# Relative-position attention with a routed feed-forward layer: row stores and skewed reads issued in turn, w1 loaded in two halves, the second normalisation made by GpSimd, all five orders rewritten

## The chip, the cores and the metric

One Trainium2 chip, 8 cores, the same program on each, with one eighth of the batch on each core and no exchange between them. The metric is the device time in microseconds of the slowest core. A TensorE matmul of float32 is issued as two instructions in the profile, so the counts of float32 matmuls there are twice those in the code.

## The reference

The input x has 64 sequences of 64 tokens and 128 features, with a context of the same shape.

```
a   = layernorm(x)
q   = a @ w_q ; k = ctx @ w_k ; v = ctx @ w_v          16 heads of 8
ac  = (q + b_u) @ k^T
bd  = left_shift((q + b_v) @ (pe @ w_p)^T)             row i of it is shifted by i
P   = softmax((ac + bd) / sqrt(8), masked)
x   = x + (P @ v) @ w_o
a2  = layernorm(x)
e*  = argmax(a2 @ Wg + bg)                             8 experts, one per token
x   = x + (gelu(a2 @ W1[e*] + b1[e*]) @ W2[e*] + b2[e*])
```

## The kernel before, in words

A core has 8 sequences of 64 tokens, which are 4 tiles of 128 tokens (n = 0 to 3). The attention scores are made in 8 units (u = 0 to 7): a unit is one tile and one half of the heads, 128 rows by 512 columns. The feed-forward layer has 8 chunks (`CHUNKS`), each one tile and four of the eight experts, and computes all experts for all tokens; a bias matmul ("pick") adds minus 2^100 where an expert was not chosen, so that gelu gives zero there.

The order of work on each engine is a list written out by hand (`PE_ORDER`, `DVE_ORDER`, `ACT_ORDER`, `POOL_ORDER`, `SP_ORDER`). Each engine walks through its own list in order and waits on semaphores for its operands and for its PSUM banks. So a waiting item holds all that stands behind it in its list. SP's list issues DMAs.

The stages, with the names in the lists:

- SP first issues x in three pieces (tile 0, tile 1, tiles 2 and 3; L213), then `k_in` (w_k and the transposed context, 320 KB), the mask, `lt` and `b12`, and after them w1 whole (512 KB, item `load 0`, L222). ScalarE issues `fr` and `po`.
- First normalisation in three groups (tile 0, tile 1, tiles 2 and 3): VectorE `stats1` (L369 to L374), GpSimd `root1` (L255), VectorE `ln1` (L378), TensorE `xT` (L483), ScalarE `xTe`, TensorE `q` (L494), ScalarE `qv` and `qu`. `pos` and VectorE `pblk` (L383) make the position matrix, `k` (L498) and ScalarE `kblk` the keys, `v` (L504) and `val` the values.
- `G u` (L516) multiplies queries by positions, VectorE `gm u` (L388) masks the result into `g_sb`. `G u` reuses the PSUM banks of `G u-2` and waits for its `gm`.
- The shift of rows is made through DRAM. SP `store u` (L228) writes `g_sb[u]` to `g_dram` (264 KB) once `gm u` is done. SP `shift u` (L236) waits until that store has landed and then issues two reads of 128 KB with a row pitch that is one element short, into `bd[u]`.
- `S u` (L531 the mask, L538 the scores) waits for its bank, for u = 0 and 1 until `gm 6` and `gm 7` are done, later until `add u-2` is done. VectorE `add u` (L406) adds `bd[u]` and takes the row maximum, eight instructions a unit; it waits for both reads of `shift u`. GpSimd `sub u` (L295) subtracts the maximum, ScalarE `exp`, TensorE `T u` (L553) transposes, ScalarE `pT`.
- For each tile TensorE `PV` (L566, L572), VectorE `rden`, `att`, TensorE `proj` (L578), VectorE `x1` (L418), `bn2`, `aggr2` (L422 to L427), GpSimd `root2` (L300), VectorE `ln2` (L430), TensorE `x2T` (L583), ScalarE `x2e`, TensorE `gate` (L586), VectorE `top`, `key` (L439), `first`, `oh`, TensorE `ohT`, ScalarE `ohe`.
- For each chunk TensorE `U` (L603, with w1), `pick` (L614), ScalarE `gelu`, TensorE `Y` (L628, with w2), and for each tile VectorE `y` (L453) and SP's store of the output (L239).
- `x2T`, `gate` and `ohT` share one PSUM bank and wait for each other's readers.
- `warm` (L467), `fill6` (L471) and `fill7` (L475) are matmuls on zeros whose result nobody reads; the number behind them is how many.

The lines that the change touches are the five lists, `UNITS` and `CHUNKS`, the SP block L219 to L236, the branch `ln2` at L428 to L431 and the wait on w1 in `U`.

Of the kernel before, what the change touches and what calls it, by code (L numbers as in the profile page):

```python
# [39 lines left out]
UNITS = [(0, 1), (1, 2), (2, 3), (3, 4), (4, 5), (5, 6), (6, 7), (7, 8)]  # L40
PE_ORDER = [
# [6 lines left out]
    ("x2T", 1), ("pick", 0), ("pick", 1), ("proj", 2), ("gate", 1), ("U", 2), ("PV", 3), ("U", 3), ("ohT", 1),  # L48
# [649 lines left out]
```

## Time and profile before

| | us |
|---|---|
| two runs | 63.09 and 64.42, median 63.75 |
| profiled execution, its own time | 63.38 |
| its span, from the first to the last instruction, slowest core (core 0) | 61.6 |
| spans of the eight cores | 61.6, 60.3, 60.2, 59.9, 61.0, 60.8, 59.9, 61.4 |

The profiled execution lies 1.78 us above its span, and 0.37 us below the median. The mean granted TensorE clock is 1.000 on every core. On core 0 TensorE is busy for 55.4 us, VectorE for 33.2 us, ScalarE for 24.8 us and GpSimd for 23.8 us of the 61.6 us. Busy TensorE includes the matmuls on zeros.

### The profile page before, as it was taken

Reading aid. Unit: us, or ns where it says so; the run is one execution under the profiler, and the core shown is the slowest. Engines: PE = TensorE matmul, PEld = TensorE weight load, DVE = VectorE, ACT = ScalarE, POOL = GpSimd, SP = SyncE. Lnnn points to the kernel's source line nnn. Section 1 sums busy time; section 2 is a strip of 40 time slices with the busy share of each in tenths; the row PEclk is TensorE's granted clock in tenths of the full one; section 3 lists DMA queues with packets and bytes.
Section 4 is the critical chain, followed back from the end, with each engine's and each line's share of the span. In section 5 each row is a group of like instructions: output and inputs, shape, how many; then the busy total and the mean of one; then the engine's idle time right before and its main releaser. Section 6 shows DMA issues by size and latency. Waiting matters only on the chain.

```text
span 61.6 us, 1727 instructions; the slowest of 8 cores (59.9 to 61.6 us)
## 1 busy us (share of the span) xinstructions
PE 55.4 (90%) x618; PEld 38.6 (63%) x618; DVE 33.2 (54%) x207; ACT 24.8 (40%) x50; POOL 23.8 (39%) x37
## 2 busy tenths in 40 slices
PE   3999209999999999999999989999999999999950
PEld 1245106554463235647457469989899999999930
DVE  0072088782839687406996999985764810500110
ACT  0901204819643044552442077239948014044300
POOL 6963048888990647610095154600300300000000
PEclk9999999999999999999999999999999999999999
DMA  0786890459997977877960000000000010020101
GB/s 0 212 136 120 270 312 32 148 203 354 146 209 261 293 247 160 266 220 112 217 277 21 0 5 11 5 0 0 11 0 0 0 43 0 0 53 0 33 10 43
DMA packets 4696, 6.82 MB, mean 111 GB/s; under 512 B 752, under 2 KB 2256, under 8 KB 4688
## 3 DMA queue, kind: packets, MB, share of 16 engines
q1 hardware_dynamic: 4400, 6.45, 38.4%
q10 hardware_dynamic: 288, 0.27, 1.4%
q8 instruction: 5, 0.08, 0.5%
q14 instruction: 3, 0.02, 0.1%
HBM read 4.29 MB, written 2.42 MB: 109 GB/s over the span
## 4 chain that ended last, share of the span: by engine, by line
PE 80%; DMA 10%; DVE 3%; ACT 1%; SPq 1%; issue 1%
PE ps L603 13%; PE ps L628 12%; DMA x_in<-in_x 10%; PE ps L538 8%; PE ps L553 7%; PE ps L471 6%; PE ps L516 6%; PE ps L566 4%; PE ps L467 4%; PE ps L475 3%; PE ps L614 3%; PE ps L572 3%; PE ps L531 3%; PE ps L504 2%; PE ps L498 1%; SPq L213 1%
## 5 line engine op out<-in xcount | busy, mean ns | idle before, releaser
L295 POOL TENSOR_TENSOR sc<-sc,top_s 128x512 f32<-128x512 f32 x8 | 8.3, 1043 | 11.5 <-DVE top_s L406 11.5
L406 DVE CUSTOM_DVE_ANT_0 sc<-ps,bd 128x64 f32<-128x64 f32 x64 | 10.0, 220 | 1.0 <-PE ps L538 0.5
L603 PE MATMUL ps<-x2T,w 128*128 128x128 f32 x64 | 9.0, 283 | 0.0
L628 PE MATMUL ps<-w,hm 128*128 128x128 f32 x64 | 8.6, 280 | 0.0
L467 PE MATMUL ps<-warm 128*128 128x512 bf16 x23 | 7.6, 464 | 1.0 <-POOL warm L244 1.0
L603 PEld LDWEIGHTS ps<-x2T,w 128*128 128x128 f32 x64 | 7.8, 192 | 0.2
L628 PEld LDWEIGHTS ps<-w,hm 128*128 128x128 f32 x64 | 7.8, 192 | 0.0
L388 DVE TENSOR_TENSOR g_sb<-ps,po 128x512 f32<-128x512 f32 x8 | 5.3, 689 | 3.4 <-PE ps L516 3.4
L343 ACT ACTIVATE sc<-sc 128x512 f32<-128x512 f32 x8 | 5.0, 625 | 5.1 <-POOL sc L295 5.1
L346 ACT ACTIVATE probT<-ps 128x512 f32<-128x512 f32 x8 | 4.7, 597 | 4.9 <-PE ps L553 4.9
L410 DVE RECIPROCAL rden<-ps 128x128 f32<-128x128 f32 x4 | 3.8, 956 | 3.6 <-PE ps L572 3.5
L467 PEld LDWEIGHTS ps<-warm 128*128 128x128 bf16 x23 | 2.4, 117 | 4.9 <-issue 3.1
L406 DVE DVE_READ_ACCUMULATOR2_ANT top_s<- 128x1 f32 x64 | 5.3, 83 | 0.2 <-issue 0.2
L300 POOL TENSOR_TENSOR rstd<-vare,mhalf 128x1 f32<-128x1 f32 x4 | 2.2, 551 | 8.2 <-DVE vare L427 8.1
L538 PE MATMUL ps<-kblk,qu 32*64 32x256 f32 x64 | 5.3, 400 | 0.0
L357 ACT ACTIVATE hm<-ps 128x512 f32<-128x512 f32 x8 | 4.7, 596 | 1.2 <-PE ps L614 1.2
L553 PE MATMUL ps<-fr,sc 128*128 128x128 f32 x32 | 4.9, 280 | 0.1
L471 PE MATMUL ps<-warm 128*128 128x512 bf16 x16 | 4.5, 383 | 0.0
L553 PEld LDWEIGHTS ps<-fr,sc 128*128 128x128 f32 x32 | 3.6, 140 | 1.3 <-issue 0.8
L369 DVE BATCH_NORM_STATS2 stats<-x_in 128x6 f32<-128x128 f32 x4 | 1.1, 290 | 5.8 <-DMA x_in<-in_x 5.8
L516 PE MATMUL ps<-pblk,qv 32*128 32x256 f32 x32 | 4.1, 424 | 0.0
L453 DVE TENSOR_TENSOR y<-ps,x 128x128 f32<-128x128 f32 x4 | 1.1, 287 | 5.3 <-PE ps L630 5.3
(84 smaller groups left out, 82.8 us busy)
## 6 DMA issues: line engine op xcount, KB each, us to landing
shifted_rows<-g_sb SPq DMA_DIRECT2D x8, 264.0 KB, 3.2
bd<-shifted_rows SPq DMA_DIRECT2D x16, 128.0 KB, 3.6
w<-in_w SPq DMA_DIRECT2D x2, 512.0 KB, 6.0
k_in<-in_kin SPq DMA_DIRECT2D x1, 320.0 KB, 6.5
out<-y SPq DMA_DIRECT2D x4, 64.0 KB, 1.5
lt<-in_late SPq DMA_DIRECT2D x1, 176.0 KB, 6.1
fr<-in_front ACTq DMA_DIRECT2D x1, 131.0 KB, 2.7
x_in<-in_x SPq DMA_DIRECT2D x2, 64.0 KB, 2.6
```

The costliest lines, as they stand in the source:

```text
L295: pool.tensor_tensor(sc[:, u, :, :], sc[:, u, :, :], top_s[:, u, :].unsqueeze(2).broadcast_to([128, HU, T]), ALU.subtract)\
L343: act.activation(sc[:, u, :, :], sc[:, u, :, :], ACT.Exp, scale=SCALE).then_inc(S["prob"], 1)
L346: act.activation(probT[:, u, :, :], turn_ps[u % 2].rearrange("p (q t) -> p q t", q=4), ACT.Copy)\
L388: dve.tensor_tensor(g_sb[:, u, 0:W].rearrange("p (g h c) -> p g h c", g=2, h=HG), g_ps[u % 2].rearrange("p g (h c) -> p g h c", h=HG), rea ...
L406: dve.tensor_tensor_reduce(sc[:, u, h, :], bank[:, at:at + T], bd[:, u, T * h:T * h + T], 1.0, -3.0e38, ALU.add, ALU.max, top_s[:, u, h:h ...
L467: pe.matmul(warm_ps, warm[:], warm[:].unsqueeze(1).broadcast_to([128, 4, 128]), start=True, stop=True)
L471: pe.matmul(ps[:, 6, :], warm[:], warm[:].unsqueeze(1).broadcast_to([128, 4, 128]), start=True, stop=True)
L516: last = pe.matmul(ps[:, g, 0:W // 2], qv[rows, 128 * t:128 * t + 128], pblk[rows, :, :].rearrange("p h c -> p (h c)"), start=True, stop=True)
L538: last = pe.matmul(ps[64 * bp:64 * bp + 64, g, 0:W // 2], qu[rows, T * b:T * b + T], kblk[rows, b, :, :].rearrange("p h j -> p (h j)"), st ...
L553: last = pe.transpose(turn_ps[u % 2][:, 128 * q:128 * q + 128], flat[:, 128 * q:128 * q + 128], ident)
L603: pe.matmul(hid_ps[n % 4][:, at:at + cols], w1[:, e * D:(e + 1) * D], x2T[:, t0:t1, :].rearrange("k t c -> k (t c)"), start=(e == e0), sto ...
L628: pe.matmul(y_ps[t % 2], hm[:, t, e, :], w2[:, e * D:(e + 1) * D], start=(e == 0), stop=False)
```

## The change

SP now issues stores and shifts in turn, after three stores ahead. w1 comes in two halves by expert; the first half is issued where the whole was, the second and w2 at the end, behind a wait for the last shift. The second chunk is now tile 1 with the first four experts, and the third is tile 0 with the last four, so `U 0` and `U 1` need the first half of w1 only. `ln2` moves from VectorE to GpSimd with the same operation. All lists are rewritten.

In `PE_ORDER` the matmuls on zeros stand as follows. Before: 13 ahead of `xT 0`, 10 between it and `S 0` (1, 1, 2, 3, 3), then 16 `fill6` and 9 `fill7`, 48 in all. After: 12, then 15 (2, 2, 1, 1, 3, 3, 3), then 19 `fill6` and 6 `fill7`, 52 in all.

```diff
 PE_ORDER = [
-    ("warm", 13), ("xT", 0), ("pos", 0), ("warm", 1), ("q", 0), ("xT", 1), ("G", 0), ("G", 1), ("warm", 1),
-    ("q", 1), ("k", 0), ("xT", 2), ("G", 2), ("G", 3), ("warm", 2), ("q", 2), ("warm", 3), ("G", 4), ("G", 5),
-    ("warm", 3), ("G", 6), ("v", 0), ("G", 7), ("S", 0), ("fill6", 2), ("S", 1), ("fill6", 5), ("S", 2),
-    ("fill6", 3), ("S", 3), ("fill6", 1), ("T", 0), ("fill6", 3), ("T", 1), ("S", 4), ("fill6", 2), ("PV", 0),
-    ("T", 2), ("fill7", 5), ("proj", 0), ("S", 5), ("T", 3), ("fill7", 4), ("PV", 1), ("S", 6), ("S", 7), ("T", 4),
-    ("x2T", 0), ("proj", 1), ("gate", 0), ("T", 5), ("U", 0), ("PV", 2), ("U", 1), ("T", 6), ("ohT", 0), ("T", 7),
-    ("x2T", 1), ("pick", 0), ("pick", 1), ("proj", 2), ("gate", 1), ("U", 2), ("PV", 3), ("U", 3), ("ohT", 1),
...
+    ("warm", 11), ("warm", 1), ("xT", 0), ("pos", 0), ("warm", 2), ("q", 0), ("xT", 1), ("warm", 2), ("G", 0),
+    ("warm", 1), ("q", 1), ("G", 1), ("warm", 1), ("k", 0), ("G", 2), ("G", 3), ("xT", 2), ("warm", 3), ("q", 2),
+    ("warm", 3), ("G", 4), ("G", 5), ("warm", 3), ("G", 6), ("v", 0), ("G", 7), ("S", 0), ("fill6", 2), ("S", 1),
+    ("fill6", 4), ("S", 2), ("fill6", 9), ("T", 0), ("S", 3), ("fill6", 2), ("T", 1), ("S", 4), ("fill6", 2),
+    ("PV", 0), ("T", 2), ("fill7", 5), ("proj", 0), ("fill7", 1), ("T", 3), ("S", 5), ("S", 6), ("PV", 1), ("T", 4),
+    ("S", 7), ("x2T", 0), ("gate", 0), ("T", 5), ("proj", 1), ("U", 0), ("PV", 2), ("T", 6), ("ohT", 0), ("T", 7),
+    ("x2T", 1), ("pick", 0), ("proj", 2), ("gate", 1), ("U", 1), ("U", 2), ("PV", 3), ("ohT", 1), ("U", 3),
...
 DVE_ORDER = [
-    ("stats1", 0), ("stats1", 1), ("ln1", 0), ("stats1", 2), ("pblk", 0), ("ln1", 1), ("ln1", 2), ("gm", 0),
-    ("any", 0), ("gm", 1), ("gm", 2), ("gm", 3), ("gm", 4), ("gm", 5), ("gm", 6), ("gm", 7), ("add", 0), ("add", 1),
-    ("add", 2), ("add", 3), ("rden", 0), ("att", 0), ("add", 4), ("x1", 0), ("bn2", 0), ("aggr2", 0), ("add", 5),
-    ("rden", 1), ("ln2", 0), ("att", 1), ("add", 6), ("x1", 1), ("bn2", 1), ("aggr2", 1), ("add", 7), ("top", 0),
...
+    ("stats1", 0), ("stats1", 1), ("ln1", 0), ("ln1", 1), ("pblk", 0), ("stats1", 2), ("gm", 0), ("gm", 1),
+    ("ln1", 2), ("gm", 2), ("gm", 3), ("gm", 4), ("gm", 5), ("gm", 6), ("any", 0), ("gm", 7), ("add", 0),
+    ("add", 1), ("add", 2), ("add", 3), ("rden", 0), ("att", 0), ("add", 4), ("x1", 0), ("bn2", 0), ("aggr2", 0),
+    ("add", 5), ("rden", 1), ("add", 6), ("att", 1), ("add", 7), ("x1", 1), ("top", 0), ("bn2", 1), ("key", 0),
+    ("aggr2", 1), ("first", 0), ("oh", 0), ("rden", 2), ("att", 2), ("top", 1), ("x1", 2), ("key", 1), ("first", 1),
...
 POOL_ORDER = [
     ("root1", 0), ("root1", 1), ("root1", 2), ("mask", 0), ("bias", 0), ("block", 0), ("sub", 0), ("sub", 1),
-    ("sub", 2), ("sub", 3), ("sub", 4), ("root2", 0), ("sub", 5), ("sub", 6), ("root2", 1), ("sub", 7),
-    ("root2", 2), ("root2", 3),
+    ("sub", 2), ("sub", 3), ("sub", 4), ("root2", 0), ("ln2", 0), ("sub", 5), ("sub", 6), ("sub", 7), ("root2", 1),
+    ("ln2", 1), ("root2", 2), ("ln2", 2), ("root2", 3), ("ln2", 3),
 SP_ORDER = [
-    ("load", 0), ("store", 0), ("store", 1), ("store", 2), ("store", 3), ("shift", 0), ("shift", 1), ("shift", 2),
-    ("store", 4), ("store", 5), ("shift", 3), ("store", 6), ("shift", 4), ("store", 7), ("shift", 5), ("shift", 6),
-    ("shift", 7), ("load", 1),
+    ("load", 0), ("store", 0), ("store", 1), ("store", 2), ("shift", 0), ("store", 3), ("shift", 1), ("store", 4),
+    ("shift", 2), ("store", 5), ("shift", 3), ("store", 6), ("shift", 4), ("store", 7), ("shift", 5), ("shift", 6),
+    ("shift", 7), ("load", 1), ("load", 2),
-CHUNKS = ((0, 1, 0, 4), (0, 1, 4, 8), (1, 2, 0, 4), (1, 2, 4, 8), (2, 3, 0, 4), (2, 3, 4, 8), (3, 4, 0, 4), (3, 4, 4, 8))
+CHUNKS = ((0, 1, 0, 4), (1, 2, 0, 4), (0, 1, 4, 8), (1, 2, 4, 8), (2, 3, 0, 4), (2, 3, 4, 8), (3, 4, 0, 4), (3, 4, 4, 8))
...
+                    if n:
+                        sp.wait_ge(S[f"bd{len(READS) - 1}"], 32)
+                    half = slice(E * D // 2 * n, E * D // 2 * (n + 1))
+                    if n < 2:
+                        sp.dma_start(w1[:, half], w1_in[:, half]).then_inc(S[f"w1_in{n}"], 16)
+                    else:
+                        sp.dma_start(w2[:], w2_in).then_inc(S["w2_in"], 16)
...
+                elif what == "ln2":
+                    pool.wait_ge(S["rstd2"], n + 1)
+                    pool.wait_ge(S["mv2"], n + 1)
+                    pool.wait_ge(S["x1"], n + 1)
+                    pool.tensor_scalar(xn2[:, n, :], x1[:, n, :], mv2[:, n, 0:1], rstd2[:, n:n + 1],
+                                      ALU.subtract, ALU.mult).then_inc(S["xn2"], 1)
...
-                    pe.wait_ge(S["w1_in"], 16)
+                    pe.wait_ge(S[f"w1_in{e0 // 4}"], 16)
```

ScalarE's list changes too: `qu 0` goes ahead of `xTe 1`, `kblk 1` ahead of `qv 2`, and the copies and gelus of the second half are interleaved anew (gelu 2 behind ohe 2).

## Rows read from the trace of the kernel before

**Rows 1.** The chain that ended last, core 0: start, length, engine and line.
```profile
1.64 5.90 DMA x_in<-in_x
...
10.64 0.86 PE ps L498 x2
...
11.72 1.08 PE ps L516 x8
...
15.14 0.75 PE ps L467 x3
...
18.34 0.22 PE ps L531 x2
...
59.26 0.07 PE ps L630
```

**Rows 2.** Spans and granted clock of three cores.
```profile
core 0: 61.6 us, clock 1.000
...
core 3: 59.9 us, clock 1.000
core 4: 61.0 us, clock 1.000
```

**Rows 3.** Timeline of core 0, VectorE: start, length, engine, operation, idle before.
```profile
7.56 0.49 DVE L369 BATCH_NORM_STATS2 stats<-x_in 128x6 f32<-128x128 f32 x2 [2.58 <-DMA x_in<-in_x]
...
8.73 0.34 DVE L378 TENSOR_SCALAR xn<-x_in,mv,rstd 128x128 f32<-128x128 f32 x1
...
10.13 0.69 DVE L388 TENSOR_TENSOR g_sb<-ps,po 128x512 f32<-128x512 f32 x1 [0.25 <-PE ps L516]
```

**Rows 4.** Timeline of core 3, TensorE: xT 0, G 0, G 4 with G 5, S 0.
```profile
5.91 0.27 PE L483 MATMUL ps<-fr,xn 128*128 128x128 f32 x1
...
7.49 0.81 PE L516 MATMUL ps<-pblk,qv 32*128 32x256 f32 x8
...
12.59 0.80 PE L516 MATMUL ps<-pblk,qv 32*128 32x256 f32 x8
...
16.52 0.28 PE L531 MATMUL ps<-mask_neg,query_of 64*128 64x256 bf16 x2
```

**Rows 5.** Waits of core 4: us in total, times, longest.
```profile
DVE sc L406 <- DMA bd<-shifted_rows: 1.7, 1, 1.7
```

**Rows 6.** DMA issues of core 0: KB each, median us from issue to landing.
```profile
shifted_rows<-g_sb SPq DMA_DIRECT2D x8, 264.0 KB, 3.2
bd<-shifted_rows SPq DMA_DIRECT2D x16, 128.0 KB, 3.6
...
k_in<-in_kin SPq DMA_DIRECT2D x1, 320.0 KB, 6.5
```

**Rows 7.** Timeline of core 0, SP's issues: the last three shifts.
```profile
23.78 4.43 SPq L236 DMA_DIRECT2D bd<-shifted_rows  x6
```

**Rows 8.** Groups by line and shape, core 0: busy, mean ns of one, idle before.
```profile
L406 DVE CUSTOM_DVE_ANT_0 sc<-ps,bd 128x64 f32<-128x64 f32 x64 | 10.0, 220 | 1.0 <-PE ps L538 0.5 <-DMA bd<-shifted_rows 0.2
...
L287 POOL TENSOR_SCALAR pick<-lt 32x1024 bf16<-32x1024 f32 x1 | 2.8, 2778 | 0.2 <-POOL b_parts L282 0.2
...
L300 POOL TENSOR_TENSOR rstd<-vare,mhalf 128x1 f32<-128x1 f32 x4 | 2.2, 551 | 8.2 <-DVE vare L427 8.1
...
L430 DVE TENSOR_SCALAR xn<-x,mv,rstd 128x128 f32<-128x128 f32 x4 | 1.3, 318 | 0.3 <-POOL rstd L300 0.3
...
L260 POOL TENSOR_SCALAR mask_neg<-mask_f 128x64 bf16<-128x64 f32 x1 | 0.5, 452 | 0.1
```

**Rows 9.** Timeline of core 0: x1 1 and its variance, then sub 7 beside key 0.
```profile
35.99 0.35 DVE L418 SCALAR_TENSOR_TENSOR x<-ps,any_key,x_in 128x128 f32<-128x128 f32 x1
...
36.92 0.15 DVE L427 TENSOR_SCALAR vare<-mv 128x1 f32<-128x1 f32 x1
...
38.56 1.04 POOL L295 TENSOR_TENSOR sc<-sc,top_s 128x512 f32<-128x512 f32 x1 [0.85 <-DVE top_s L406]
38.64 0.98 DVE L439 SCALAR_TENSOR_TENSOR key<-logit,top,lt 128x8 f32<-128x8 f32 x1
```

More of the change, by code:

```diff
@@ L37 @@
 L_WV, L_ONES, L_WO, L_WG, L_ORDER, L_OTHERS, L_BG, L_END = 0, 128, 192, 320, 328, 336, 344, 352
[L40 removed]
 PE_ORDER = [
[6 rows of a table removed]
[L48 removed]
[3 rows of a table removed]
+    ("warm", 11), ("warm", 1), ("xT", 0), ("pos", 0), ("warm", 2), ("q", 0), ("xT", 1), ("warm", 2), ("G", 0),
[6 rows of a table added]
+    ("x2T", 2), ("pick", 1), ("Y", 0), ("gate", 2), ("proj", 3), ("pick", 2), ("pick", 3), ("U", 4), ("Y", 1),
@@ L52 @@
+    ("ohT", 2), ("U", 5), ("x2T", 3), ("pick", 4), ("Y", 2), ("gate", 3), ("U", 6), ("pick", 5), ("U", 7),
+    ("ohT", 3), ("Y", 3), ("Y", 4), ("pick", 6), ("Y", 5), ("pick", 7), ("Y", 6), ("Y", 7),
 ]
 DVE_ORDER = [
-    ("stats1", 0), ("stats1", 1), ("ln1", 0), ("stats1", 2), ("pblk", 0), ("ln1", 1), ("ln1", 2), ("gm", 0),
-    ("any", 0), ("gm", 1), ("gm", 2), ("gm", 3), ("gm", 4), ("gm", 5), ("gm", 6), ("gm", 7), ("add", 0), ("add", 1),
-    ("add", 2), ("add", 3), ("rden", 0), ("att", 0), ("add", 4), ("x1", 0), ("bn2", 0), ("aggr2", 0), ("add", 5),
@@ L57 @@
-    ("rden", 1), ("ln2", 0), ("att", 1), ("add", 6), ("x1", 1), ("bn2", 1), ("aggr2", 1), ("add", 7), ("top", 0),
-    ("key", 0), ("first", 0), ("ln2", 1), ("oh", 0), ("rden", 2), ("att", 2), ("x1", 2), ("top", 1), ("bn2", 2),
[3 rows of a table removed]
+    ("stats1", 0), ("stats1", 1), ("ln1", 0), ("ln1", 1), ("pblk", 0), ("stats1", 2), ("gm", 0), ("gm", 1),
+    ("ln1", 2), ("gm", 2), ("gm", 3), ("gm", 4), ("gm", 5), ("gm", 6), ("any", 0), ("gm", 7), ("add", 0),
+    ("add", 1), ("add", 2), ("add", 3), ("rden", 0), ("att", 0), ("add", 4), ("x1", 0), ("bn2", 0), ("aggr2", 0),
@@ L62 @@
+    ("add", 5), ("rden", 1), ("add", 6), ("att", 1), ("add", 7), ("x1", 1), ("top", 0), ("bn2", 1), ("key", 0),
+    ("aggr2", 1), ("first", 0), ("oh", 0), ("rden", 2), ("att", 2), ("top", 1), ("x1", 2), ("key", 1), ("first", 1),
+    ("oh", 1), ("bn2", 2), ("aggr2", 2), ("rden", 3), ("att", 3), ("top", 2), ("x1", 3), ("key", 2), ("bn2", 3),
+    ("aggr2", 3), ("first", 2), ("oh", 2), ("y", 0), ("top", 3), ("key", 3), ("first", 3), ("oh", 3), ("y", 1),
+    ("y", 2), ("y", 3),
 ]
 ACT_ORDER = [
-    ("xTe", 0), ("qv", 0), ("xTe", 1), ("qu", 0), ("qu", 1), ("qv", 1), ("kblk", 0), ("xTe", 2), ("qv", 2),
@@ L196, in xattn_moe_kernel @@
         warm_ps = ps[:, 7, :]
-        names = """front posn k_in late mask_in b12_in w1_in w2_in out
+        names = """front posn k_in late mask_in b12_in w1_in0 w1_in1 w2_in out
             warm zero_val zero_g zero_oh mhalf mask_f mask_neg query_of ident_h any
@@ L220, in _ @@
                 if what == "load":
-                    dst, src, done = ((w1, w1_in, "w1_in"), (w2, w2_in, "w2_in"))[n]
-                    sp.dma_start(dst[:], src).then_inc(S[done], 16)
+                    if n:
[5 more added lines that the diff above has]
+                        sp.dma_start(w2[:], w2_in).then_inc(S["w2_in"], 16)
                     continue
-                first, last = UNITS[n]
                 if what == "store":
-                    sp.wait_ge(S["gm"], last)
+                    sp.wait_ge(S["gm"], n + 1)
                     sp.wait_ge(S["zero_g"], 1)
-                    sp.dma_start(g_dram[first:last].rearrange("u p c -> p u c"), g_sb[:, first:last, :])\
-                      .then_inc(S[f"g_out{first}"], 16)
+                    sp.dma_start(g_dram[n], g_sb[:, n, :]).then_inc(S[f"g_out{n}"], 16)
                 elif what == "shift":
-                    sp.wait_ge(S[f"g_out{first}"], 16)
+                    first, last = READS[n]
+                    for u in range(first, last):
+                        sp.wait_ge(S[f"g_out{u}"], 16)
                     for bp in range(2):
@@ L235, in _ @@
                                        [[GROW - 1, T], [128 * GROW, last - first], [1, W]])
-                        sp.dma_start(bd[64 * bp:64 * bp + 64, first:last, :], skew).then_inc(S[f"bd{first}"], 16)
+                        sp.dma_start(bd[64 * bp:64 * bp + 64, first:last, :], skew).then_inc(S[f"bd{n}"], 16)
             for n in range(NT):
@@ L401, in _ @@
                     dve.wait_ge(S["S_ps"], u + 1)
-                    group = [a for a, b in UNITS if a <= u < b][0]
+                    group = [g for g, (a, b) in enumerate(READS) if a <= u < b][0]
                     dve.wait_ge(S[f"bd{group}"], 32)
@@ L427, in _ @@
                     dve.tensor_scalar(vare2[:, n:n + 1], mv2[:, n, 1:2], EPS, None, ALU.add).then_inc(S["vare2"], 1)
-                elif what == "ln2":
-                    dve.wait_ge(S["rstd2"], n + 1)
-                    dve.tensor_scalar(xn2[:, n, :], x1[:, n, :], mv2[:, n, 0:1], rstd2[:, n:n + 1],
-                                      ALU.subtract, ALU.mult).then_inc(S["xn2"], 1)
                 elif what == "top":
```

10 lines of the change are left out of this document (6 added, 4 removed), and 6 rows, old and new, of tables (DVE_ORDER, PE_ORDER).

## The prediction

> **What bounds the kernel now.** I read the chain of waits of the slowest core first. It has one long piece that is not TensorE: the third piece of x, issued at 1.64 us, which lands 5.90 us later, at 7.54 us [rows 1]. From about 9.1 us to 59.33 us the chain is TensorE almost alone, one list item behind the other, `S 0` at 18.34 us and the last matmul ending at 59.26 + 0.07 = 59.33 us. So on core 0 two numbers make the time: when TensorE gets to `S 0`, and the 40.99 us from there to the last matmul. Behind that come 61.6 - 59.33 = 2.27 us for the last `y` and its store, and 1.78 us outside the span.
>
> The second view is the table of cores, because the metric is the slowest one. Core 0 spans 61.6 us, core 3 only 59.9 us, core 4 lies between with 61.0 us, all with granted clock 1.000 [rows 2]. The timelines say why. On core 0 VectorE stands for 2.58 us until the third piece of x is there, because `stats1 2` stands ahead of `pblk` and `ln1 1` in its list; only then come `ln1 1` at 8.73 us and `gm 0` at 10.13 us [rows 3]. On core 3 that piece came early: `xT 0` is at 5.91 us, `G 0` at 7.49, `G 4` at 12.59 and `S 0` at 16.52 us [rows 4], 1.82 us ahead of core 0, and its span is 1.7 us shorter. Core 4 starts early too, but its VectorE waits 1.7 us for shifted rows [rows 5], and it ends late by another way. So there are two troubles: a late piece of x on some cores, late shifted rows on others.
>
> **The front, cores where x is late.** In the new VectorE list `ln1 1` and `pblk` come ahead of `stats1 2`. Both can run at about 5.3 to 6.1 us, as their inputs (tile 1, `pos`) are there before 6 us. So `G 0` no longer waits for the third piece. VectorE meets `stats1 2` at 7.56 us and is done with it at 8.47 us (its two statistics, two aggregates and one add end where `pblk` and `ln1 1` start now, near 8.4 to 8.5). Then come `gm 0` and `gm 1`, 0.69 us each [rows 3], to 9.9 us, and `ln1 2`, about 0.6 us, to 10.5 us. TensorE needs that for `xT 2`. Does it wait there? That depends on TensorE's own list, which I add up on the core without the late piece.
>
> **The front, TensorE's list.** One warm matmul fewer stands ahead of `xT 0`. A warm costs 0.75 / 3 = 0.25 us [rows 1], so `xT 0` moves on core 3 from 5.91 to 5.66 us. From `xT 0` to `G 0` it was 7.49 - 5.91 = 1.58 us [rows 4]; three more warms stand there, 0.75 us if nothing hides them, nothing if ScalarE's copies of `xT 0` and `q 0` cover them. Bounds 1.58 and 2.33 us; I take 1.75, since `G 0` waits for both copies anyway: `G 0` at 7.4 us. From `G 0` to `G 4` it was 12.59 - 7.49 = 5.10 us. The same real items stand there after the change (G 0 to G 3, q 1, q 2, k, xT 2), with 8 warms where there were 6: 5.10 + 0.50 = 5.60 us, so `G 4` at 13.0 us. From `G 4` to `S 0` the list is unchanged, 16.52 - 12.59 = 3.93 us: `S 0` at 16.95 us. On core 0, with an earlier `xT 0`, it is some 0.3 us less.
>
> Two waits could break this sum. `xT 2` stands 1.1 + 0.86 us and a few warms behind `G 1`: two G cost 1.08 us, k costs 0.86 us [rows 1]. That puts it near 10.8 us on core 0 against `ln1 2` ready at 10.5 us: 0.3 us to spare. And `k` is now reached about 1.8 us after `G 0` starts (two G, one q, two warms), near 8.8 us, while `k_in`, issued at 2.1 us, lands 6.5 us later [rows 6], at 8.6 us. Before, `k` ran at 10.64 us [rows 1], 2 us after its input. So the cover shrinks from 2.0 to 0.2 us. Halving the early w1 takes 256 KB out of the queue behind `k_in`; I count it as nothing, bounds 0 and 1 us of gain in its landing.
>
> So all cores would reach `S 0` at about 16.6 to 17.1 us. For core 0 that is 1.3 to 1.7 us earlier, for core 3 about 0.4 us later. The cores move together, and the best one pays.
>
> **Stores and shifts.** An issue costs SP some 0.6 us for a read, 4.43 / 6 = 0.74 us with its waits at the end of the old order [rows 7]. The last shift was issued until 28.21 us. In the new order a store waits behind a shift that waits for an older store: `shift 0` must wait 3.2 us [rows 6] for `store 0`, so `store 3` goes out some 1.5 us after its data is ready. But every shift finds its store landed or nearly so. Starting with `gm 0` at 8.7 to 9.2 us, I step through SP's list with 0.5 us for a store, 1.2 us for a shift and 3.2 to 4.2 us for the landing of a store: shift 0 is issued until 13 us, shift 1 until 15, shift 2 until 16.5, shift 3 until 18.5, shift 4 until 20, shift 7 until 25.5 us. With 3.6 us to land [rows 6], up to 5, the rows of unit 1 are there at 19 to 20 us and those of unit 7 at 29 to 31 us. Who needs them? `S 3` waits for `add 1`. In the new list nine fillers and `T 0` stand between `S 2` and `S 3`, so `S 3` comes near 23 us and `add 1` has some 2 us to spare. `add 7` is due near 35 us. So the 1.7 us wait of core 4 [rows 5], of which under 1 us reached TensorE, goes, and nothing takes its place. If the rows of unit 1 landed after 21.5 us instead, each us beyond costs one us.
>
> The second half of w1 and w2 now wait for the last shift, so they are issued near 30 us and land by about 36 us. `U 2` needs the half near 41 us and `Y 0` needs w2 near 44 us. Cost nothing; the cover is 5 us. The output stores behind them on SP's queue start near 50 us.
>
> **S 0 to the end.** The real items are the same, and the fillers are 19 + 6 = 25 where they were 16 + 9 = 25. So 40.99 us stays, plus new waits. I walked through the lists and found one: `x2T 1`. `add 6` now goes ahead of `att 1`, and `add 7` ahead of `x1 1`; each add costs 10.0 / 8 = 1.25 us [rows 8]. That brings `x1 1` to about 19.5 us behind `S 0`. From `x1 1` to its variance it was 36.92 + 0.15 - 35.99 = 1.08 us [rows 9]; `top 0` and `key 0` now stand in between, some 0.45 us. Then GpSimd: the root 0.55 us [rows 8] and `ln2`. The trace has no such `ln2` on GpSimd. VectorE takes 0.32 us [rows 8]. GpSimd's nearest rows are the same kind of instruction at 64 elements, 0.45 us, and at 1024, 2.78 us [rows 8]. The slope between them is 2.33 / 960 = 2.4 ns an element, so 128 elements give 0.61 us by estimate; bounds 0.45 and 2.78 us. I take 0.61, next to the row of 64 elements. Sum: 19.5 + 1.53 + 0.55 + 0.61 = 22.2 us behind `S 0`, and TensorE gets there at about 21.9: a wait of 0.3 us. Bounds: nothing and 0.7 us, the latter if `key 0` is held. For tiles 0, 2 and 3 the same sum leaves 0.9 us or more of cover, since TensorE has whole U or Y items ahead of `x2T`. What leaves VectorE, 4 x 0.32 us, is worth nothing by itself; it had idle time.
>
> One row shows that `key` can be held: `key 0` took 0.98 us, exactly beside a GpSimd `sub` of 1.04 us, and both ended at 39.6 us [rows 9]. After the change GpSimd has four more operations, at most 4 x 0.61 us in which such a VectorE instruction could be held, and only the one ahead of `x2T 1` lies near the path. The Trainium skill, "GPSIMD Engine Reference", section "Key points", states a rule that speaks against the move: GpSimd "shares its SBUF interfaces with VectorE", with contention for VectorE instructions in a two-port mode or with two SBUF inputs. By that rule the two engines lose to each other what the list gained; by the row the loss is one 0.7 us event, and the sum would go from 62.4 to 62.8 us.
>
> **The sum.** `S 0` 16.95 + 40.99 + 0.3 (x2T 1) = 58.24 us for the last matmul, + 2.27 = 60.5 us of span, + 1.78 = 62.3 us. Eight cores scatter, and the slowest counts: where tile 1 of x is late, `xT 0` is late by 0.1 to 0.3 us. I add 0.1: **62.4 us**. Against the profiled execution (63.38) that is 1.0 us less, against the median (63.75) 1.35 us or 2.1%. A change under 2% is about what a measurement of this kernel can't tell from none.
>
> **Rivals.** (a) A load becomes the bound of the front: `k` has 0.2 us of cover and `xT 2` 0.3 us. If `k_in` or the third piece of x lands 1 us later than in this trace on one core of eight, TensorE stands there and 0.8 us of the gain goes: 63.2 us. For it: landings on the eight cores differ by 2 us. Against it: core 0 was already the worst of eight, and less w1 is in the queue.
> (b) The rows come later, since each store now waits behind a shift: the bank wait at `S 2` or `S 3` costs 1 us, 63.4 us. Against it: the last shift is issued near 25.5 instead of 28.2 us.
> (c) It goes better. The warms ahead of `G 0` hide wholly and `x2T 1` does not wait: -0.2 - 0.3 - 0.2 (less scatter): 61.7 us.
> (d) Slower: `ln2` on GpSimd costs what the 1024-element row shows, 2.78 us, because its cost is per instruction with pointer scalars and not per element. Then `x2T 1` comes 2.2 us later, and `x2T 2` and `x2T 3` overrun their 0.9 us of cover by 1.3 us each: 62.4 + 2.2 + 2.6 = 67.2 us. It decides from about 2.1 us an operation on, where the waits sum to 2.7 us and the kernel is slower than 65.0. For it only that the form isn't in the trace; against it the 0.45 us row.
>
> **Chances.** Forecast 0.51 (its own range 61.9 to 63.0), (a) 0.18, (b) 0.08, (c) 0.17, (d) 0.06. Faster by over 2% means under 62.48 us: all of (c), 0.17, and 0.6 of the forecast, 0.31: 0.48. Slower means over 65.0 us: (d), 0.06. The rest, 0.46, lies within 2%. For the range I take 61.6 to 63.5 us: it reaches (c) on one side and (a) and (b) on the other and leaves (d) out.
>
> **What would show it.** The spans of the eight cores lie within 0.8 us, where they lay 1.7 us apart. `G 0` starts before 7.6 us on all cores, `gm 0` near 8.5 to 9.2, `S 0` near 17.0. VectorE shows no wait on bd that reaches TensorE, and SP's last shift is issued by 26 us. GpSimd's `ln2` shows about 0.6 us. From `S 0` to the last matmul it is 41.0 to 41.6 us. I am wrong if TensorE waits at `k` or `xT 2`, if it waits for over 0.7 us at any `x2T`, or if the granted clock falls below 1.000 somewhere.

## The result, and the profile after

The changed kernel takes 63.70 us (median of 11 runs, 63.54 to 63.92). The kernel before, run beside it, has a median of 64.33 us (10 runs, 63.09 to 65.35). In 34 of the 61 runs of the kernel before that stand beside the experiments, and in none of the changed kernel, one to three cores had a lower mean granted clock (0.947 or 0.973) and took longer; the ratio leaves such runs out, so it can lie above one although the median of all runs fell by 1.0%. It is 1.0092, with a 95% interval of 1.0068 to 1.0116. Of the kernel before only three of the ten runs can be in it (63.09, 63.09 and 63.24 us); the 25 that count beside the experiments have a median of 63.35 us, which would make it 1.0055. So the change makes the kernel 0.5 to 0.9% slower, where 2.1% faster was forecast: 62.4 us, with 63.5 us as the end of the range. The profiled execution took 63.81 us.

Four cores of the table of the changed kernel:

```profile
core 0: 61.6 us, clock 1.000
...
core 3: 60.8 us, clock 1.000
...
core 5: 60.6 us, clock 1.000
...
core 7: 61.9 us, clock 1.000
```

All spans but those of cores 3 and 5 lie between 61.0 and 61.9 us. Before they lay between 59.9 and 61.6 us [rows 2 for three of them]. The cores did move together (1.3 us apart, where it was 1.7 us and 0.8 us was forecast), but towards the slow end. Core 7 is now the slowest. Three pieces of its chain (start, length, engine, line, count):

```profile
0.98 5.30 PE ps L474 x12
...
12.26 0.65 PE ps L474 x3
...
57.64 1.91 PE ps L635 x16
```

The chain begins with the 12 warms, where that of the slowest core before began with the third piece of x [rows 1]. The twelve take 5.30 us, 0.44 us each. Three warms at 12.26 us take 0.65 us, 0.22 us each. The same instruction costs half as much at 12 us, while the granted clock is shown as 1.00 throughout. The chain ends with `Y`, 57.64 + 1.91 = 59.55 us, and its bias matmul.

TensorE on core 7: `xT 0`, `G 0`, `G 4`, `S 0`, then `gate 0` and `x2T 1`:

```profile
6.07 0.42 PE L490 MATMUL ps<-fr,xn 128*128 128x128 f32 x1
...
8.03 0.70 PE L523 MATMUL ps<-pblk,qv 32*128 32x256 f32 x4
...
14.01 0.80 PE L523 MATMUL ps<-pblk,qv 32*128 32x256 f32 x8
...
17.95 0.28 PE L538 MATMUL ps<-mask_neg,query_of 64*128 64x256 bf16 x2
...
35.86 0.36 PE L593 MATMUL ps<-lt,x2T 128*128 128x8 f32 x2 [0.46 <-ACT x2T L361]
...
40.35 0.30 PE L590 MATMUL ps<-fr,xn 128*128 128x128 f32 x1 [0.18 <-POOL xn L311]
```

The same on core 3, row for row the answer to [rows 4]:

```profile
5.51 0.27 PE L490 MATMUL ps<-fr,xn 128*128 128x128 f32 x1
...
7.11 0.70 PE L523 MATMUL ps<-pblk,qv 32*128 32x256 f32 x4
...
12.93 0.80 PE L523 MATMUL ps<-pblk,qv 32*128 32x256 f32 x8
...
16.86 0.28 PE L538 MATMUL ps<-mask_neg,query_of 64*128 64x256 bf16 x2
```

Core 3 was at 5.91, 7.49, 12.59 and 16.52 us. It starts 0.40 us earlier now, but gets to `S 0` 0.34 us later. From `S 0` to the last matmul it is 41.65 to 41.66 us on all eight cores. Before it was 41.04 to 41.08 us on five cores, and 41.54 to 41.84 us on three that waited for rows of unit 1 at `S 3`. Core 0 of before reached `S 0` at 18.27 us by its timeline and ended its last matmul at 59.31 us; core 7 of after reaches it at 17.95 and ends at 59.60 us. So the slowest core gains 0.32 us ahead of `S 0` and loses 0.61 us behind it. The 0.61 us is lost on every core that did not wait for rows before; the 0.32 us compares two cores of two executions.

### The profile page after: what moved, and what is told of

Its sections match the earlier page's. It is cut to its first block, busy times and chain, and to the rows that moved or that the text cites. A ratio compares the mean times of both kernels' runs of the same rounds, so it can differ in the third digit from the quotient of the medians.

```text
span 61.9 us, 1740 instructions; the slowest of 8 cores (60.6 to 61.9 us)
## 1 busy us (share of the span) xinstructions
PE 57.8 (93%) x622; PEld 39.5 (64%) x622; DVE 32.7 (53%) x203; ACT 24.9 (40%) x50; POOL 26.9 (44%) x41
## 4 chain that ended last, share of the span: by engine, by line
PE 81%; DVE 7%; POOL 4%; issue 4%; POOLq 0%
PE ps L474 14%; PE ps L635 12%; PE ps L610 11%; PE ps L478 7%; PE ps L545 7%; PE ps L523 5%; DVE sc L417 3%; PE ps L560 3%; PE ps L621 3%; PE ps L573 3%; PE ps L538 2%; PE ps L579 2%; PE ps L482 2%; DVE xn L389 2%; PE ps L511 2%
## 5 line engine op out<-in xcount | busy, mean ns | idle before, releaser
L474 PE MATMUL ps<-warm 128*128 128x512 bf16 x27 | 9.8, 497 | 1.0 <-POOL warm L249 1.0
L474 PEld LDWEIGHTS ps<-warm 128*128 128x128 bf16 x27 | 3.2, 126 | 5.3 <-issue 3.8
L478 PE MATMUL ps<-warm 128*128 128x512 bf16 x19 | 5.0, 382 | 0.0
L260 POOL TENSOR_TENSOR rstd<-vare,mhalf 128x1 f32<-128x1 f32 (+1 forms) x3 | 1.8, 608 | 3.6 <-DVE vare L385 3.5
```

The source lines that it names most:

```text
L474: pe.matmul(warm_ps, warm[:], warm[:].unsqueeze(1).broadcast_to([128, 4, 128]), start=True, stop=True)
L478: pe.matmul(ps[:, 6, :], warm[:], warm[:].unsqueeze(1).broadcast_to([128, 4, 128]), start=True, stop=True)
```

## The experiments

**1. Fewer warms ahead of xT 0.** On core 7 VectorE had made the first tile at 4.74 + 0.35 = 5.09 us, and the warms held `xT 0` until 6.07 us:

```profile
4.74 0.35 DVE L389 TENSOR_SCALAR xn<-x_in,mv,rstd 128x128 f32<-128x128 f32 x1
...
10.56 1.22 DVE L389 TENSOR_SCALAR xn<-x_in,mv,rstd 128x128 f32<-128x128 f32 x2
```

```diff
-    ("warm", 11), ("warm", 1), ("xT", 0), ...
+    ("warm", 7), ("warm", 1), ("xT", 0), ...
```

> The changed kernel with 8 warm matmuls ahead of xT 0 in place of 12. Theory A (front): in the changed kernel the front is set by TensorE alone; the slowest cores ran all 12 warms at 0.43 us each and reached xT 0 at 6.1 to 6.3 us, though tile 0 is ready near 5.0 to 5.2. With 8 warms (0.98 + 8 x 0.43 = 4.4 us) xT 0 starts at its input, 5.0 to 5.8 us on all cores, S 0 comes 0.3 to 0.8 us earlier on the slowest core, and the time falls from 63.7 to 62.9 to 63.3 us. Rival B (clock): TensorE steps to its full pace only after so much work; fewer warms leave the real items at half pace, and the time stays at 63.7 or rises. Rival C (time lost behind S 0): S 0 earlier, end not; 63.7 us.

Measured: 64.96 us, ratio 1.0272 (1.0197 to 1.0346). The profiled execution took 67.05 us, because of core 5 alone; the others resemble those of the remaining runs. Two of its cores, first core 1, then core 2 (`xT 0`, `G 0`, `S 0`):

```profile
5.06 0.48 PE L490 MATMUL ps<-fr,xn 128*128 128x128 f32 x1 [0.48 <-DVE xn L389]
...
8.14 1.22 PE L523 MATMUL ps<-pblk,qv 32*128 32x256 f32 x4
...
18.54 0.28 PE L538 MATMUL ps<-mask_neg,query_of 64*128 64x256 bf16 x2
```

```profile
4.96 0.33 PE L490 MATMUL ps<-fr,xn 128*128 128x128 f32 x1 [0.60 <-DVE xn L389]
...
6.61 0.70 PE L523 MATMUL ps<-pblk,qv 32*128 32x256 f32 x4
...
16.36 0.28 PE L538 MATMUL ps<-mask_neg,query_of 64*128 64x256 bf16 x2
```

Both reach `xT 0` about 1 us earlier, after an idle piece of 0.5 to 0.6 us. Core 2 keeps the gain: `S 0` at 16.36 us. On core 1 `G 0` takes 1.22 instead of 0.70 us, so TensorE still works at half pace at 8 us, and `S 0` comes at 18.54 us, later than on any core of the changed kernel. Cores 0 and 4 did the same. On core 5, which stood idle for 1.85 us ahead of `xT 0`, the granted clock itself was 0.50, the 1.2 GHz level, between 8 and 14 us. The warms are on the path, but leaving four of them out costs more than it gives. Leaving out one or two was not tried.

**2. ln2 back on VectorE**, one instruction a tile: for tile 0 behind `rden 1`, as in the old list, for the others near their old places (`ln2 1` behind `oh 0`, where it stood ahead of it).

```diff
-    ... ("root2", 0), ("ln2", 0), ("sub", 5), ...       # POOL
+    ... ("root2", 0), ("sub", 5), ...
-    ... ("rden", 1), ("add", 6), ...                    # DVE
+    ... ("rden", 1), ("ln2", 0), ("add", 6), ...
```

> The changed kernel with the second normalisation back on VectorE. Theory A: GpSimd's 0.80 us in place of 0.32 us costs only at x2T 1, where TensorE waited 0.2 us; the time from S 0 to the last matmul falls by 0.2 to 0.3 us, the whole from 63.7 to 63.4 to 63.5 us. Rival C: the move to GpSimd is what ate the gain: the time falls by 0.6 us or more, to 63.1 us or less. Either way x2T 0, 2 and 3 show no wait on the normalisation.

Measured: 63.97 us, ratio 1.0129 (1.0074 to 1.0183). From `S 0` to the last matmul 41.93 us, 0.27 us more. TensorE on core 3, `gate 0` and `proj 2`:

```profile
34.85 0.36 PE L591 MATMUL ps<-lt,x2T 128*128 128x8 f32 x2 [0.46 <-ACT x2T L355]
...
40.13 0.49 PE L583 MATMUL ps<-lt,attT 128*128 128x128 f32 x2 [0.49 <-DVE attT L418]
```

The wait at `x2T 1` is gone, but a longer one of 0.49 us stands at `proj 2`, since VectorE makes its `att 2` later (39.78 instead of 39.06 us on core 3 of the changed kernel, whose `S 0` is 0.08 us earlier). With these lists GpSimd's `ln2` is a gain of 0.27 us; it isn't where the time was lost.

**3. The kernel before with a part of the new front of VectorE's list.** `ln1 1` and `pblk` go ahead of `stats1 2`, as in the change. But `ln1 2` stays ahead of `gm 0`, where the changed kernel has it behind `gm 0` and `gm 1`.

```diff
-    ... ("ln1", 0), ("stats1", 2), ("pblk", 0), ("ln1", 1), ("ln1", 2), ...
+    ... ("ln1", 0), ("ln1", 1), ("pblk", 0), ("stats1", 2), ("ln1", 2), ...
```

> The kernel before with one edit: VectorE does ln1 1 and pblk ahead of stats1 2, as the changed kernel does. Theory A: on cores where the third piece of x is late (7.3 us and later) G 0 starts near 7.2 us in place of 9.2, but xT 2, G 4 and S 0 still hang on ln1 2, so S 0 there comes 0.5 to 1.2 us earlier; the slowest core then is one whose TensorE took full pace late. Time 62.5 to 62.9 us against 63.1 in undisturbed runs. Rival: the late x isn't what makes the slowest core in most runs, and the time stays within 0.2 us of the kernel before.

Measured: 63.28 us (12 runs), ratio 1.0018 (0.9972 to 1.0063). No gain in the ratio, although `G 0` comes at 7.08 to 8.04 us on all cores (7.48 to 9.38 us before). Experiment 7 shows where it goes.

**4. The changed kernel with two fillers where nine stood.**

```diff
-    ("fill6", 4), ("S", 2), ("fill6", 9), ("T", 0), ("S", 3), ...
+    ("fill6", 4), ("S", 2), ("fill6", 2), ("T", 0), ("S", 3), ...
```

> The changed kernel with 2 matmuls on zeros in place of 9 between S 2 and T 0. Seven fewer are 7 x 0.23 = 1.6 us of TensorE. Theory A: behind S 0 the changed kernel's TensorE is held by its own list and not by rows or by VectorE, as all shifted rows land 2 to 3 us before they are due; part of the 1.6 us comes back, limited by sub 0 and exp 0 ahead of T 0 and by add 1 ahead of S 3: the time falls by 0.5 to 1.2 us. Rival D: the fillers stand where a wait would be (rows of unit 1 for S 3, pT for PV 0), the 1.6 us turn into waits, and the time stays within 0.2 us.

Measured: 63.46 us, ratio 1.0023 (0.9976 to 1.007). Three cores run from `S 0` to the end in 40.14 to 40.15 us, 1.5 us less. Others give it back, as core 1 at `S 3`, which runs 41.65 us as if nothing had been taken out:

```profile
23.07 0.29 PE L538 MATMUL ps<-mask_neg,query_of 64*128 64x256 bf16 x2 [0.94 <-DVE top_s L417]
```

That 0.94 us is a wait for `add 1`. The chain of core 1 has the rows of unit 1 ahead of `add 1`, landing at 14.39 + 6.79 = 21.18 us:

```profile
14.39 6.79 DMA bd<-shifted_rows
```

So the nine fillers do cover a late transfer. Whether all nine are needed, experiment 11 shows.

**5. The kernel before with the new order of stores and shifts and w1 in halves.**

```diff
-    ... ("store", 3), ("shift", 0), ("shift", 1), ("shift", 2), ("store", 4), ...
+    ... ("shift", 0), ("store", 3), ("shift", 1), ("store", 4), ("shift", 2), ...
```

> The kernel before with the new SP list (store and shift in turn) and w1 in two halves, the lists of the four other engines as they were. Theory A (the DMA stage is bound by its bytes, about 4.2 MB a core at some 190 GB/s, and not by SP's order): rows of unit 1 still land 6 us and more after their issue on some cores, TensorE still waits up to 0.8 us at S 2 or S 3 there, and the time is that of the kernel before within 0.3 us. Rival E (the order matters, as forecast): the last shift is issued 2 us earlier, no core waits for rows, every core needs 41.05 us from S 0 to the end, and the time falls by 0.5 us.

Measured: 64.78 us, ratio 0.9965 (0.9881 to 1.0049, a wide interval). Core 4, first its wait for rows, then SP's last three shifts:

```profile
DVE sc L411 <- DMA bd<-shifted_rows: 1.0, 1, 1.0
```

```profile
23.42 4.74 SPq L241 DMA_DIRECT2D bd<-shifted_rows  x6
```

The rows are still late and the last shift is issued until 28.16 us, where it was 28.21 us on core 0 of before [rows 7]; the means over eight cores are 27.8 and 27.6 us. TensorE itself waited less: at `S 3` on two cores, 0.33 us at most, where it was three cores and 0.72 us. That is one execution of each.

**6. GpSimd's mask work only after all of xn is made.** `ln1 2` takes 1.22 us on core 7 of the changed kernel (the second row above), against 0.60 us on six cores of before and 0.65 us on a seventh (on the eighth it is not shown by itself). This is what GpSimd does in that time on core 7:

```profile
10.54 0.40 POOL L275 CAST part_hi<-b 96x256 bf16<-96x256 f32 x1
11.02 0.67 POOL L277 TENSOR_TENSOR rest<-b,part_hi 96x256 f32<-96x256 f32 x1
...
39.41 0.80 POOL L311 TENSOR_SCALAR xn<-x,mv,rstd 128x128 f32<-128x128 f32 x1
```

```diff
                 elif what == "mask":
+                    pool.wait_ge(S["xn"], NT)
                     pool.wait_ge(S["mask_in"], 16)
```

> The changed kernel with one more wait: GpSimd starts its mask and bias work only when all four tiles of the first normalisation are made. Theory F (VectorE's ln1 on tiles 2 and 3 is held by GpSimd's work beside it: 1.2 us for the two where the kernel before needed 0.60): the two take 0.60 to 0.65 us on every core, xT 2 no longer waits, S 0 comes 0.1 to 0.3 us earlier. Rival: 1.2 us comes from the x tile or the clock, and stays. Time between 63.4 and 63.7 us; GpSimd's later end of pick costs nothing before 30 us.

Measured: 63.80 us, ratio 1.0046 (0.9991 to 1.0101). VectorE on core 0:

```profile
10.42 0.59 DVE L390 TENSOR_SCALAR xn<-x_in,mv,rstd 128x128 f32<-128x128 f32 x2
```

`ln1 2` takes 0.59 us on all eight cores, so it was GpSimd's work that held it. Not all of that work does: on core 0 of before `ln1 2` took 0.60 us from 9.28 us, beside GpSimd's cast of the mask at 9.20 us and `mask_neg` at 9.52 us. From `G 0` to `S 0` it is now 9.75 us on every core, where it was 9.75 on the two quickest and up to 9.99 us on the others. That is worth 0.1 to 0.2 us on those cores, and the time doesn't show it.

**7. Experiments 3 and 5 together.**

> The kernel before with both parts: new SP list with w1 in halves, and VectorE's ln1 1 and pblk ahead of stats1 2. TensorE's list and ln2 as before. Theory A: S 0 at 17.0 to 17.9 us on all cores (the full pace of TensorE comes late on some), 41.05 us behind it plus up to 0.8 us of waits for rows: 63.0 to 63.4 us, as the ln1 edit alone. Rival E: without waits for rows 62.5 us.

Measured: 63.33 us (63.18 to 63.52), ratio 0.997 (0.9927 to 1.0013). TensorE on core 3: `xT 0`, `G 0`, `G 3`, `S 0`:

```profile
6.50 0.27 PE L488 MATMUL ps<-fr,xn 128*128 128x128 f32 x1
...
8.09 0.81 PE L521 MATMUL ps<-pblk,qv 32*128 32x256 f32 x8 [0.35 <-ACT qv L325]
...
11.71 0.70 PE L521 MATMUL ps<-pblk,qv 32*128 32x256 f32 x4 [0.56 <-DVE g_sb L393]
...
17.89 0.28 PE L536 MATMUL ps<-mask_neg,query_of 64*128 64x256 bf16 x2
```

VectorE on the same core, `pblk` and `ln1 2`:

```profile
6.98 0.42 DVE L388 TENSOR_TENSOR pblk<-ps,fr 128x256 f32<-128x256 f32 x1 [1.54 <-PE ps L492]
...
9.03 0.60 DVE L383 TENSOR_SCALAR xn<-x_in,mv,rstd 128x128 f32<-128x128 f32 x2 [0.81 <-POOL rstd L260]
```

From `G 0` to `S 0` the old TensorE list takes 17.89 - 8.09 = 9.80 us here. On core 3 of before, whose third piece of x was early, it took 16.52 - 7.49 = 9.03 us [rows 4], and on core 0 of before 18.27 - 9.38 = 8.89 us. So what got ready while TensorE stood for x explains 0.14 us of the difference and not more. The rest is the edit's own. TensorE now stands at `G 3` for VectorE's `gm 1`, which is behind `ln1 2` in its list, and `ln1 2` waits 0.81 us for GpSimd's root. Before, `pblk` and `ln1 1` stood between `stats1 2` and `ln1 2` and covered that root (0.21 us of wait on core 0 of before); now nothing does. The third piece of x was in time on this core, as VectorE shows no wait for it and waited 1.54 us for TensorE's `pos` instead. All eight cores of experiments 3 and 7 show that 0.81 us. The changed kernel has `gm 0` and `gm 1` in this place, so the two experiments test `G 0` without the late x, but not the front of the changed kernel.

**8. The changed kernel with the old order of stores and shifts**, the reverse of experiment 5.

> The changed kernel with the stores and shifts in the order of before, all else as changed. Theory A: rows of unit 1 land within 0.5 us of where they do in the changed kernel, the nine fillers ahead of T 0 cover VectorE's wait for them, S 0 to the end stays 41.66 us and the time 63.7 us. Rival E: unit 1 lands 1 us or more later, TensorE waits at S 3 on several cores, and the time rises by 0.5 us.

Measured: 63.73 us, ratio 1.0034 (0.9984 to 1.0085), and 41.65 to 41.66 us from `S 0` to the end. The fillers of this kernel cover the rows in either order, so this run could show a loss alone, and it shows none. With experiment 5: the order of stores and shifts makes no difference that the time shows.

**9. T 5 ahead of gate 0.**

```diff
-    ... ("x2T", 0), ("gate", 0), ("T", 5), ("proj", 1), ...
+    ... ("x2T", 0), ("T", 5), ("gate", 0), ("proj", 1), ...
```

> The changed kernel with T 5 moved ahead of gate 0. In the changed kernel TensorE waits 0.46 us at gate 0 for ScalarE's copy of x2T 0, because proj 1 no longer stands between. Theory A (the new places of items with a reader cost the stretch from S 0 to the last matmul 0.61 us, this wait most of it): T 5, 0.5 to 0.6 us, covers the wait, and the stretch falls from 41.66 to 41.2 us, the time by 0.4 us, to 63.3. Rival B (the wait is only one face of VectorE's and ScalarE's pace): the wait comes back at the next item that needs them (T 5 for exp 5, or x2T 1), and the stretch stays within 0.15 us of 41.66.

Measured: 63.76 us, ratio 1.0039 (0.9999 to 1.0079), and 41.70 to 41.72 us. TensorE and ScalarE on core 3:

```profile
36.05 0.66 PE L560 MATMUL ps<-fr,sc 128*128 128x128 f32 x4 [0.89 <-ACT sc L354]
```

```profile
35.21 0.28 ACT L361 ACTIVATE x2T<-ps 128x128 f32<-128x128 f32 x1 [2.58 <-PE ps L590]
35.38 0.62 ACT L354 ACTIVATE sc<-sc 128x512 f32<-128x512 f32 x1
```

The rival was right. `T 5` waits 0.89 us, for `exp 5`. That exponential stands behind the copy of `x2T 0` in ScalarE's list and starts at 35.38 us. TensorE was moved past one wait and met the next one for the same engine.

**10. Three warms fewer between G 0 and G 4.**

```diff
-    ("warm", 1), ("q", 1), ("G", 1), ("warm", 1), ("k", 0), ... ("warm", 3), ("G", 4)
+    ("q", 1), ("G", 1), ("k", 0), ... ("warm", 2), ("G", 4)
```

> The changed kernel with three of its warm matmuls behind G 0 left out (before q 1, before k 0, one of three before G 4), so 5 stand between G 0 and G 4 where the kernel before had 6. Theory A (each matmul on zeros there costs its 0.21 us, and the front's loss from G 0 to G 4 is these): G 0 to G 4 falls from 5.82 to 5.2 us on the best cores, S 0 comes 0.6 us earlier and the time falls by 0.5 us. Rival B (behind G 0 TensorE is paced by q's copies and by gm, so the warms only fill waits): G 4 moves by less than 0.2 us, idle time of 0.2 us or more shows at G 1, k, xT 2 or G 4.

Measured: 63.68 us, ratio 0.9989 (0.9913 to 1.0065). TensorE on core 5: `G 0`, `xT 2`, `G 4`:

```profile
8.03 0.70 PE L523 MATMUL ps<-pblk,qv 32*128 32x256 f32 x4
...
11.71 0.44 PE L490 MATMUL ps<-fr,xn 128*128 128x128 f32 x2 [0.23 <-DVE xn L389]
...
13.88 0.81 PE L523 MATMUL ps<-pblk,qv 32*128 32x256 f32 x8
```

`G 0` to `G 4` takes 13.88 - 8.03 = 5.85 us on this core, and 5.55 us on core 3 (12.06 - 6.51), for 5.98 us on core 7 and 5.82 us on core 3 of the changed kernel. The truth lies between the theories: of 0.63 us taken out, 0.27 us is saved where `ln1 2` is in time (four cores), and about 0.1 us where TensorE waits for it at `xT 2` (the other four).

**11. Experiments 9 and 10, and six fillers where nine stood.**

```diff
-    ... ("S", 2), ("fill6", 9), ("T", 0), ...
+    ... ("S", 2), ("fill6", 6), ("T", 0), ...
```

> Both edits (T 5 ahead of gate 0, three warms fewer) and six fillers where nine stood between S 2 and T 0. If matmuls on zeros and the one wait are what the change lost: S 0 0.6 us earlier, the stretch from S 0 to the last matmul 41.66 - 0.46 - 0.63 = 40.6 us where the rows of unit 1 are in time, time 62.4 to 62.6 us. If the rows of unit 1 are the bound, TensorE waits at S 3 on some cores for what the three fillers gave, and the time is 63.0 us or more.

Measured: 63.08 us (5 runs, 62.63 to 63.34), ratio 0.9868 (0.9781 to 0.9955). By its median it is the best version tried, but the interval overlaps that of experiment 12. Two cores of its table, the slowest and the quickest:

```profile
core 3: 61.1 us, clock 1.000
...
core 6: 59.5 us, clock 1.000
```

From `S 0` to the last matmul it takes 41.05 to 41.07 us on all eight cores, 0.65 us less than with nine (41.71 us in experiment 9), and no core waits at `S 3`. That is 3 x 0.22 us and nothing lost.

**12. Experiment 7 with three fillers fewer** (5 to 3 ahead of `S 2`, 3 to 2 ahead of `T 1`).

> The kernel before with the new order of stores and shifts, w1 in halves, VectorE's ln1 1 and pblk ahead of stats1 2 (as in e7), and three fewer fill6 (5 to 3 ahead of S 2, 3 to 2 ahead of T 1). If the rows of unit 0 and 1 have cover left, the stretch from S 0 to the last matmul falls from 41.05 by 0.6 us and the time from 63.3 to 62.7; if they bind, TensorE waits at S 2 or S 3 for the same 0.4 to 0.6 us and the time stays at 63.2 to 63.4.

Measured: 63.38 us, ratio 0.9942 (0.9896 to 0.9989). Its median is within 0.05 us of that of experiment 7. On four cores of the profiled execution the stretch took 40.4 to 40.6 us; the other four waited 0.95 to 1.45 us at `S 3` and took 41.4 to 41.9 us. Counted ahead of `S 3`, 8 fillers stand in this list and in experiment 4, and both wait there; 10 stood in the kernel before, with short waits on some cores; with 12, in experiment 11, no core waits; the changed kernel has 15. (Experiments 4 and 11 and the changed kernel have `T 0` ahead of `S 3` as well.) So the rows of unit 1 set how many fillers can go.

## Why the prediction was wrong

The forecast for the slowest core was `xT 0` 5.66, `G 0` 7.40, `G 4` 13.0, `S 0` 16.95, last matmul 58.24 us. Core 7 measured 6.07, 8.03, 14.01, 17.95 and 59.60 us. The 1.36 us between the last two split as follows.

- **"A warm costs 0.25 us, so xT 0 moves from 5.91 to 5.66 us": 0.41 us.** The price came from warms at 15 us [rows 1] and the starting point from core 3, one of the quick ones. At the start a warm costs 0.44 us. On five of eight cores (0, 1, 2, 4 and 7) all twelve ran so, the last one nearly so on core 2, and `xT 0` came at 6.06 to 6.08 us. The row was there to read, on core 5 of the kernel before, with thirteen:

```profile
6.40 0.27 PE L483 MATMUL ps<-fr,xn 128*128 128x128 f32 x1
```

6.40 - 0.44 = 5.96 us would have been the term for the slowest core.

- **"xT 0 to G 0, 1.58 to 2.33 us, I take 1.75": 0.22 us.** The three added warms do hide behind ScalarE's copies (1.60 us on core 3, where it was 1.58 us). On core 7 it is 1.96 us, as the half pace reaches into this stretch (`xT 0` lasts 0.42 instead of 0.27 us).

- **"The same real items, with 8 warms where there were 6: 5.60 us": 0.38 us.** On core 3 it measured 5.82 us for 5.10. By the distances between starts the eight warms took 1.86 us and the six 1.40, so that term (0.50) was about right. As a price it was too high: experiment 10 took three warms out of this stretch and got 0.27 us back. `q 1`, `k` and `q 2` each took 0.08 to 0.09 us more between other neighbours, a term that I had at nothing. Core 7 adds 0.16 us for the late `ln1 2`. Splitting `G 0` from `G 1` costs 0.5 us by itself (0.63 us each alone, 0.75 us as a pair on core 3 of before). The pair of `G 2` and `G 3` gave it back: 1.12 us then, 0.65 us now. A wait for `gm`, as the row at 11.71 us in experiment 7 shows it, is the likely reason.

- **"G 4 to S 0 unchanged, 3.93 us"** held: 3.94 us.

- **"40.99 us stays, plus x2T 1, 0.3 us": 0.36 us.** Of this 0.05 us is a slip of reading: 40.99 us is the chain's distance, and the timeline, by which the rest is counted, has 41.04 us. The wait at `x2T 1` is 0.18 us, inside its bounds, though GpSimd's `ln2` took 0.80 us and not the 0.61 us of my slope (rows above, at 39.41 us). What I did not price was `proj 1` leaving its place between `x2T 0` and `gate 0`. `gate 0` on core 0 of before:

```profile
36.19 0.36 PE L586 MATMUL ps<-lt,x2T 128*128 128x8 f32 x2 [0.23 <-ACT x2T L350]
```

It starts 36.19 - 18.27 = 17.92 us behind `S 0`, and on core 7 of after 35.86 - 17.95 = 17.91 us. So up to `gate 0` nothing is lost, the three fillers more and three fewer included. The wait there grew from 0.23 us to 0.46 us, since `proj 1` no longer runs inside it; its 0.22 us now comes behind. The rest of the 0.61 us is lost between `U 0` and `PV 3`: about 0.25 us at `T 7` and `x2T 1` with the wait, and 0.2 us because `proj 2` and `gate 1` take 0.40 and 0.22 us between their new neighbours, where they took 0.28 and 0.14 us (core 3 of after, core 1 of before). Two smaller differences nearly cancel.

Behind the last matmul 0.03 us and outside the span 0.13 us were added; the 0.1 us that I gave to scatter comes off.

The steps on DMA failed in their sizes, and the fillers kept that from doing harm. **"Shift 7 until 25.5 us"**: on core 7 the last shift is issued until 28.00 us; w1's second half follows at 31.82 us, near the 30 us expected:

```profile
22.68 5.32 SPq L241 DMA_DIRECT2D bd<-shifted_rows  x6
31.82 0.34 SPq L225 DMA_DIRECT2D w<-in_w  x1
```

Store and shift take 3.8 and 4.0 us to land there, where core 0 of before had 3.2 and 3.6 us [rows 6]:

```profile
shifted_rows<-g_sb SPq DMA_DIRECT2D x8, 264.0 KB, 3.8
bd<-shifted_rows SPq DMA_DIRECT2D x16, 128.0 KB, 4.0
```

And **"the 1.7 us wait of core 4 goes"** is wrong as well; it is there, and only the nine fillers hide it from TensorE:

```profile
DVE sc L417 <- DMA bd<-shifted_rows: 1.6, 1, 1.6
```

I stepped through SP's list as if issue order set the pace. In experiments 5 and 8 the order moved the end of the issues little: 27.8 us in the mean of eight cores where it was 27.6 us, and 27.6 us with the new order where the old one gave 28.0 us. VectorE waited for rows with either. That the volume of all eight cores sets it is the likeliest reading, but no run changed the volume.

What held: `G 0` no longer waits for the third piece of x, `k` and `xT 2` hardly wait, ln2 on GpSimd costs a fraction of what rival (d) feared, and w2 is in time. The time ended near rivals (a) and (b), 63.2 and 63.4 us, by neither of their mechanisms. The conflict of GpSimd and VectorE was real, but at another place than the one forecast: 1.22 for 0.59 us at `ln1 2`, beside the mask work. The Trainium skill, "GPSIMD Engine Reference", section "Key points", says that GpSimd shares SBUF interfaces with VectorE; experiment 6 agrees, with that pair of numbers.

Core 0, the slowest of before, shows the same two misses ahead of `S 0`. Its `G 0` came 1.56 us earlier (7.82 for 9.38 us) but its `S 0` only 0.58 us (17.69 for 18.27 us), where 1.3 to 1.7 us were forecast. Its 13 warms of before:

```profile
0.98 4.57 PE L467 MATMUL ps<-warm 128*128 128x512 bf16 x13 [0.98 <-POOL warm L244]
```

The twelve of after took 5.30 us on this core. So `xT 0` came at 6.08 us, 0.94 us later than 5.39 - 0.25 = 5.14 us. The stretch from `G 0` to `G 4` took 5.94 us for the 5.60 us of the sum, 0.34 us more. From `xT 0` to `G 0` (1.74 us) and from `G 4` to `S 0` (3.93 us) it was as forecast. How long the half pace lasts differs between executions of one program, so the 0.94 us is in part the luck of two profiles: in this one the late x of before and a short half pace met on core 0. But of eight cores some core had a long one every time: in the eight profiled executions with twelve warms the latest `xT 0` stood at 6.07 us or later, and in the five with 13 warms at 6.40 us or later. That core tends to be the slowest, and the forecast's 5.66 us came from a quick one. Behind `S 0` the new TensorE list then spent 0.61 us more.
